# First weight source's four quarter loads issued among the first norm's deviations instead of behind the tables

## What was changed

The four quarter loads of `wp_b` are issued by GpSimd one at a time after the deviations of tiles 3, 5, 7 and 9 of sequence 0. They no longer stand behind the wait for the tables. Destination, size, queue and semaphore of each load are as before; `wv_b` and the next group of weights are still issued behind the wait for the tables.

```diff
                     if q == 0 and i == 1:
                         g_.dma_start(out=bv(O_W, 4096), in_=wqkv_a[0, :, 0:4096]).then_inc(sem["wg0"], 16)
+                    if q == 0 and i in (3, 5, 7, 9):
+
+                        h = (i - 3) // 2
+                        g_.dma_start(out=bv(O_YQ + 16384 + h * 4096, 2048), in_=wp_b[:, h * 2048:(h + 1) * 2048]).then_inc(sem["pwp"], 16)
                 if q == 0:
 
                     g_.wait_ge(sem["tabl"], 16 * 8)
-                    load_mat(O_YQ + 16384, wp_b, "pwp")
                     for k in range(4):
                         g_.dma_start(out=AP(ar, O_YQ // 2 + k * 256, [[ARENA // 2, 128], [1024, 8], [1, 256]]),
                                      in_=AP(wv_b.tensor, k * 256, [[8192, 128], [1024, 8], [1, 256]])).then_inc(sem[f"pwv{k}"], 16)
                     load_group(1)
```

## The program it belongs to

```python
def _layernorm(x, axis=-1, eps=1e-5): ...

def reference(x, w_q, w_k, w_v, w_o, Wqkv, bqkv, Wproj, bproj, gamma, G1_R, G2_R, G1_I, G2_I, ...):
    # x: (16, 2048, 1024) f32
    def attn_a(x):      # 16 heads of 64, rotary tables, softmax
        q, k, v = x @ w_q.T, x @ w_k.T, x @ w_v.T
        q, k = rope(q, cos, sin), rope(k, cos, sin)
        return softmax(q @ k.T / sqrt(64)) @ v @ w_o.T
    def ffn(x):         # complex product with W = unfold(G1, G2), 512 x 512
        ...
    def attn_b(x):      # one head of 1024, decay mask inside blocks of 128
        q, k, v = split(x @ Wqkv + bqkv)
        return softmax((q @ k.T / 32) * mask) @ v @ Wproj + bproj
    x = x + attn_a(_layernorm(x))
    x = x + ffn(_layernorm(x))
    x = x + attn_b(_layernorm(x))
    x = x + ffn(_layernorm(x))
    return x
```

## The kernel as it stood

| | |
|---|---|
| time, median of 3 runs | 2386.41 us (2384.43 to 2567.68) |
| profiled execution, its own time | 2407.95 us |
| span of the slowest core in it (core 6) | 2406.4 us |
| spans of cores 0 to 3 / 4 to 7, medians | 2381.1 / 2403.6 us |
| TensorE busy, share of the span | 93% |
| ScalarE / VectorE / GpSimd busy | 56% / 54% / 21% |
| chain that ended last, by engine | PE 85%, DVE 8%, issue 3%, ACT 2%, DMA 1% |

### One profiled run, no edit

The page is one execution under the profiler, slowest core; times in us unless marked ns, Lnnn a source line. Parts: engine busy times, 40 slices in busy tenths (PEclk is TensorE's granted clock), DMA queues, the critical chain, the costliest instruction groups (busy, mean ns, idle before and its releaser), DMA issues.

```text
span 2406.4 us, 46266 instructions; the slowest of 8 cores (2380.1 to 2406.4 us)
## 1 busy us (share of the span) xinstructions
PE 2233.2 (93%) x16152; PEld 1103.0 (46%) x16152; DVE 1295.8 (54%) x1763; ACT 1356.6 (56%) x1467; POOL 508.7 (21%) x584
## 2 busy tenths in 40 slices
PE   3699999999899998999978999999987899899998
PEld 2345555554344444444445545555533444444443
DVE  8427776675327553343474556676654755323335
ACT  4169999999932333112343888999998233312220
POOL 5187600001005442211240000000000544211112
PEclk9899999999999999999999888999999999999999
DMA  7855320005422213113233202000040322101112
GB/s 186 149 169 145 94 41 20 19 15 105 85 80 72 87 62 75 40 53 105 80 105 73 42 15 41 19 16 19 18 111 1 139 80 78 53 28 44 53 53 79
DMA packets 65182, 165.56 MB, mean 69 GB/s; under 512 B 13122, under 2 KB 33602, under 8 KB 63044
## 3 DMA queue, kind: packets, MB, share of 16 engines
q1 hardware_dynamic: 46324, 109.11, 13.6%
q0 software_dynamic: 14032, 43.52, 8.9%
q10 hardware_dynamic: 4608, 9.97, 1.3%
HBM read 131.09 MB, written 39.85 MB: 71 GB/s over the span
## 4 chain that ended last, share of the span: by engine, by line
PE 85%; DVE 8%; issue 3%; ACT 2%; DMA 1%; ACTq 1%; POOL 0%; DVEq 0%; POOLq 0%
PE ps L488 42%; PE ps L628 32%; PE ps L616 10%; PE ps L492 1%; DMA arena<-arena 1%; DVE bnst L887 1%; DVE arena L1023 1%; DVE bnst L895 1%; ACT arena L1303 1%; DVE arena L1128 0%; ACTq L1211 0%; DVE arena L918 0%; DVE arena L915 0%; DVE arena L1018 0%; DVE arena L1017 0%
## 5 line engine op out<-in xcount | busy, mean ns | idle before, releaser
L488 PE MATMUL ps<-arena 128*128 128x512 bf16 (+1 forms) x5136 | 1137.1, 378 | 64.2 <-ACT arena L1250 12.5
L1259 ACT ACTIVATE arena<-ps 128x1024 bf16<-128x1024 f32 x1024 | 1002.2, 1025 | 81.6 <-PE ps L616 64.1
L628 PE MATMUL ps<-arena 64*128 64x512 bf16 (+1 forms) x7296 | 926.2, 364 | 19.1 <-DVE arena L1018 11.2
L488 PEld LDWEIGHTS ps<-arena 128*128 128x128 bf16 x5136 | 465.1, 99 | 584.8 <-issue 102.9
L628 PEld LDWEIGHTS ps<-arena 64*128 64x128 bf16 x7296 | 399.5, 95 | 398.2 <-issue 238.7
L616 PE MATMUL ps<-arena 64*128 64x512 bf16 x2048 | 417.3, 389 | 26.7 <-ACT arena L1259 19.5
L1023 DVE RECIPROCAL arena<-arena 128x512 f32<-128x512 f32 x64 | 214.6, 3353 | 6.6
L314 POOL TENSOR_SCALAR rstd<-mv 128x1 f32<-128x1 f32 x96 | 21.6, 225 | 887.7 <-DVE mv L899 887.7
L616 PEld LDWEIGHTS ps<-arena 64*128 64x128 bf16 x2048 | 123.0, 96 | 168.5 <-issue 100.1
L1173 ACT ACTIVATE arena<-ps 128x1024 bf16<-128x1024 bf16 x64 | 65.5, 1024 | 192.4 <-PE ps L492 192.4
L1303 ACT ACTIVATE arena<-ps 128x512 bf16<-128x512 f32 x128 | 76.4, 597 | 151.2 <-PE ps L488 101.9
(11 more groups left out here) (103 smaller groups left out, 1516.4 us busy)
## 6 DMA issues: line engine op xcount, KB each, us to landing
arena<-x SPq DMA_DIRECT2D x48, 512.0 KB, 3.8
xscr<-arena SPq DMA_DIRECT2D x32, 512.0 KB, 2.6
arena<-xscr SPq DMA_DIRECT2D x32, 512.0 KB, 3.8
out<-arena SPq DMA_DIRECT2D x32, 512.0 KB, 2.6
arena<-arena SPq DMA_DIRECT2D x464, 32.0 KB, 1.9
arena<-wqkv_a POOLq DMA_DIRECT2D x7, 1536.0 KB, 13.5
arena<-aexp POOLq DMA_DIRECT2D x32, 256.0 KB, 3.0
arena<-bexp POOLq DMA_DIRECT2D x32, 256.0 KB, 3.3
```

Of the source, the lines that this page charges most:

```text
L488: return t.matmul(out, lhsT, rhs, start=(c == 0), stop=(c == last), skip_group_check=True)
L628: i = t.matmul(banks[w], l_[hf * 64:hf * 64 + 64, :], r_[hf * 64:hf * 64 + 64, :], start=start, stop=stop, tile_position=(hf * 64, 0), ski ...
L1259: c.activation(out=bv(O_P + (k % 6) * 2048, 1024), in_=ps[:, b * 512:(b + 2) * 512], func=AF.Exp, scale=0.125).then_inc(sem["ex"], 1)
```

## A guess before measuring

TensorE was taken to bound the whole span, but not the stretch before attention. A long wait cut from 11.1 to some 3 us, less perhaps a microsecond on the short one, gave 2386.4 - 7.4 = 2379 us, range 2372 to 2387.

## Timing with the edit

Run time went up by 0.95%.

In the first comparison the changed kernel took 2404.59 to 2420.22 us where the kernel before took 2384.43 and 2386.41 us: ratio 1.0095, 95% interval 1.0052 to 1.0138. Timed again, with more executions of both, it took 2389.60 us at the median beside 2387.55 us: ratio 1.0007, interval 0.9995 to 1.0018. So the change brings no gain, and no loss that can be told from zero. One sentence on the clock is needed here: executions in which a whole die ran at a lower granted TensorE clock (2477 us and more) are left out of all times and ratios, and in each of the three executions behind the first figure one or two pairs of neighbouring cores had a mean clock of 0.958 to 0.969 instead of 0.98, as the second die of the profiled execution of before, with 0.967 to 0.971, also had.

What follows compares the result with a forecast made beforehand.

Steps and rivals of the forecast that it cites:

- a gain of 7.4 us: Path into attention: shorter waits for staging DMAs, about 7 us off, entered as 2386.4 - 7.4 = 2379 us.
- a burst 2 MB shorter means a wait some 8 us shorter: GpSimd's load burst before attention: ends about 9 to 10 us sooner, cutting VectorE's long wait from 11.1 to some 3 us.
- the short wait: VectorE's shorter staging-DMA wait between first norm and attention: may grow by a microsecond as the 1536 KB load starts earlier.
- The long wait of 11.1 us: VectorE's longer wait between first norm and attention, for staging DMAs of the block two before: should shrink to some 3 us.
- A DMA share of 0.66 between 50 and 60 us: Earlier stretch receiving the quarters: DMA engines 0.66 busy, so 2 MB mostly fits beside tile and table loads.
- The rival in the prediction: Quarters delay tile and table loads; first rotated block and burst start some 10 us later, about 2390 us; no separate chance given.
- GpSimd's issues were hidden: Earlier stretch of tile statistics: GpSimd waits up to 1.1 us for each tile's statistics, which hides an issue.
- off TensorE's bound: Between first norm and attention: TensorE bounds the whole span but not here, idling 12.5 us until ScalarE is free.
- what comes behind absorbs little: From attention on: nothing absorbs the about 7 us gained, because TensorE runs nearly without gaps.

## Review

### Why the prediction was wrong

It forecast a gain of 7.4 us, and there was none: 1.0007 (0.9995 to 1.0018) in the larger comparison, with attention beginning at 148.1 us instead of 144.9.

**The main cause.** Taking the four wp_b quarters off the head of GpSimd's queue did not take traffic away from VectorE's small staging DMAs. It pulled the 1536 KB load of the next weight group forward, so that it lies beside the staging DMAs of the third block, and these land when it has landed: in both profiles of the change, on all 8 cores, VectorE's wait at the fifth block, which needs the buffer that the third has filled, ends between 0.3 us before and 0.9 us after that landing. In the kernel before it ended 3.8 to 17.6 us ahead of it. At the mean of the cores this wait grew from 6.0 to 10.1 us. A smaller one at the sixth block (3.3 us) went in exchange, and all waits for staging DMAs together rose from 12.7 to 14.5 us. With the group's load moved behind the six blocks and nothing else altered, they fell to 5.4 us and the fifth block's to 0.7; attention began at 136.8 us, and the time came to 0.9975 of before (0.9953 to 0.9996). The same move without the early quarters brought attention from 144.9 to 138.9 us. So the group's load in its old place cost 6.0 us before the change and 11.3 with it. This difference of 5.3 us outweighs what the early quarters give once that load is out of the way, which is 2.1 us at most.

**The step that failed: a burst 2 MB shorter means a wait some 8 us shorter.** The prediction took the end of the burst as what frees the staging DMAs. The burst did get shorter, 31.9 instead of 46.3 us, and ended sooner, at 110.7 instead of 116.7 us, though it began 8.4 us later. The waits grew all the same, since it is the load in flight beside a block's DMAs that holds them. The prediction saw that the group's load would start earlier, and put that at a microsecond on the short wait; this is the term that took the gain back. The counter-test: with the quarters loaded a second time at the old place, the burst ended at 124.5 us, 13.8 us later than with the change alone, and attention began no later, at 147.1 us. With wp_b not loaded at all, the waits still added up to 12.4 us. The long wait of 11.1 us, which was to shrink to 3, measured 11.6 us on the profiled core after the change. One core's row had also stood for eight: in the kernel before, the wait at the fifth block was 4.0 to 5.2 us on six cores and 9.9 and 11.1 on two, and others waited up to 7.7 us at the sixth. The forecast's own terms, 8.1 us off the long wait and 1 us on the short one, give 7.1 and not 7.4 us, which changes nothing.

**The price in the front was put at nothing.** A DMA share of 0.66 between 50 and 60 us was read as room. With the quarters it is 1.04, and on the profiled cores the sine table's store takes 13.0 us to come back instead of 3.9. The burst, which waits for the tables, starts at 78.8 us instead of 70.4 at the mean of the cores, and the first rotated block at 78.5 instead of 75.7. Of the 3.2 us by which attention begins later, 2.8 come from this block and 1.8 from the waits; a little over 1 us is regained behind the last block. The rival in the prediction, that the quarters delay the first block and the burst by some 10 us and bring the time to about 2390 us, named this delay, nearly to its size for the burst (8.4 us) and too high for the first block (2.8 us). It put the loss at nearly 4 us; of the time some 2 us can be seen, inside an interval that holds zero. And it counted on a gain from the shorter burst, where the waits grew. An attempt to have the tables on time by issuing the sine store earlier failed, since the cosine store then took 14.3 us.

**What held.** GpSimd's issues were hidden: up to the twelfth tile its deviations start within 0.4 us of before. The stretch between norm and attention is off TensorE's bound, and what comes behind absorbs little: moving the entry by 11.3 us, with the group's load moved behind the six blocks, moved the kernel from 2389.6 to 2379.2 us at the medians, where the kernel before, timed beside each, took 2387.6 and 2388.1 us.

**The first ratio, 1.0095.** It is not the work of the change. In its profile cores 0 and 1 run at a granted clock of 0.81 or less from 130 to 230 us and need 538.4 and 539.6 us for the first attention; the other six need 521.0 to 529.0. Timed again, with every core at 0.978 or more in each of the nine executions behind it, the ratio was 1.0007.

**What stays open.** No run changed the shape of the group's load. Its rows of 24 KB, its place alone at the end of the queue, or both, may be why staging DMAs wait beside it more than beside wp_b (8 KB rows) or wv_b (1 KB rows). Nor was the change tried with tables on time. The entries are of one execution of each kernel, and two profiles of the change differ by 1.5 us; the 11.3 and 6.0 us stand well clear of that, the 2.1 us do not, and without the cores that ran at a lower clock they come to 0.9.

### What to carry to other kernels

A queue is an order: taking a load off its head pulls every load behind it forward, so ask what comes to lie beside the small transfers that someone waits for. Before giving a wait to a burst, see whether it ends when the burst lands, and on how many cores; here the long wait did not before the change, and did after. A transfer moved into a stretch that is two-thirds busy is paid by whatever else has a deadline there, here the tables that gate the next loads.

### What the runs showed of the hardware

Staging DMAs of 32 KB on SyncE's and ScalarE's queues landed at a median of 5.5 and 6.3 us with the group's load on GpSimd's queue beside them, and of 2.0 and 2.1 us with it moved away (the slowest core of either kernel, all six blocks), though no queue is shared. Over all 8 cores, those of the third block, which the load meets, took 10.9 us at the median beside it and 3.3 without it. Those of the first block, beside wv_b in both kernels, took 6.7 and 6.9 us. The Trainium skill, page "DMA: Bandwidth & Descriptors", section "Issuing engines are not separate DMA queues", says that transfers started by SyncE, ScalarE and GpSimd end up on the same 16 DMA engines and interleave. The trace agrees, by the medians just given.

VectorE can be held up by a GpSimd instruction: a multiplication of 128x512 f32 elements that took 2.53 us took 9.38 us with a fill of 6.94 us on GpSimd beside it, and ended 0.3 us after the fill.

The granted clock may stay low on two neighbouring cores alone. In the first profile of the change core 1 is at 0.90 from 30 to 40 us, with TensorE busy 5.4 of 10 us, and then between 0.57 and 0.81 in every 10 us from 40 to 230, although TensorE is busy 10.0 of 10 us from 160 on. From 240 us it is at 1.00, the upper level of 2.4 GHz, with TensorE as busy as before. Core 2 falls too at first, to 0.67 from 40 to 50 us, but is at 1.00 from 140 to 260 us. What keeps cores 0 and 1 down was not found.
